# One chunk of turned h between embeddings and scores, normalised h1 in three places; the experts' first layer in float32, the last gathers divided

## What was changed

In the pair stage TensorE turns the first chunk of h of pair t+2 between the embeddings and the scores of pair t, and the other two where it turned all three. ScalarE normalises the first chunk of h1 ahead of the exponentials, the second behind them and the third where all three were. In the expert stage the first layer is one float32 matmul in place of three float32r matmuls; VectorE's split of weights and gathered rows goes away. The rows of the last expert are gathered in three portions (half, a quarter, a quarter) ahead of the additions of experts 4, 5 and 6, with a semaphore for each half; its second half is turned, and its logits taken, when the last half expert is reached.

```diff
@@ -222,11 +222,6 @@
 
         g = xs[:].rearrange("p s k n -> p (s k n)")[:, 0:RING * CH * D].rearrange("p (e c d) -> p e c d", e=RING, c=CH)
         gT = numbers[:, 0:2 * CH * 128].rearrange("p (k c n) -> p k c n", k=2, c=CH)
-        CT = CH * 128
-        gT_hi, gT_lo = [parts[:, k * 2 * CT:(k + 1) * 2 * CT].rearrange("p (k c n) -> p k c n", k=2, c=CH)
-                        for k in range(2)]
-        w1_hi, w1_lo = [parts[:, 4 * CT + k * 2 * F:4 * CT + (k + 1) * 2 * F].rearrange("p (k f) -> p k f", k=2)
-                        for k in range(2)]
         vexp = sb("vexp", [128, E, CH])
         val = sb("val", [128, E, CH])
         act1 = shared[:, :].rearrange("p (k f n) -> p k f n", k=2, f=FT)
@@ -344,11 +339,9 @@
         b_pl = sem("place_ready")
         b_ro = sem("rows_ready")
 
-        c_g = [sem("gathered_0"), sem("gathered_1"), sem("gathered_2")]
+        c_g = [[sem(f"gathered_{k}_half_{q}") for q in range(2)] for k in range(RING)]
         c_t = sem("gathered_turned")
         c_gT = sem("gT_ready")
-        c_hr = sem("gT_and_w1_rounded")
-        c_gp = sem("gT_and_w1_split")
         c_v = sem("val_logits_done")
         c_ve = sem("val_exp_done")
         c_va = sem("val_ready")
@@ -549,10 +542,15 @@
                     centre_router()
                     pe.wait_ge(s_wl, 2)
                     pe.wait_ge(s_ht0, 1)
-                for c in range(3):
-                    last = pe.matmul(B[par][:, c * XD:(c + 1) * XD], chunk(hT[:, par], c), turn_w[:],
-                                     start=True, stop=True)
-                last.then_inc(s_t0, 1)
+                turn_chunk(par, 0)
+
+            def turn_chunk(par, c):
+                return pe.matmul(B[par][:, c * XD:(c + 1) * XD], chunk(hT[:, par], c), turn_w[:],
+                                 start=True, stop=True)
+
+            def turn_h_on(par):
+                turn_chunk(par, 1)
+                turn_chunk(par, 2).then_inc(s_t0, 1)
 
             def turn_xn(t):
 
@@ -638,11 +636,14 @@
                 if there(t):
                     keys(t)
                     embed(t)
+                if there(t + 2):
+                    turn_h(t + 2, par)
+                if there(t):
                     scores(t)
                 if there(t + 3):
                     project(t + 3, 1 - par, 0)
                 if there(t + 2):
-                    turn_h(t + 2, par)
+                    turn_h_on(par)
                 if there(t):
                     turn_prob(t)
                 if there(t + 1):
@@ -775,16 +776,16 @@
                 lookup(e)
 
 
-            def turn_gathered(e):
-
-                pe.wait_ge(c_g[e % RING], 16 * CH * (e // RING + 1))
+            def turn_gathered(e, halves=(0, 1)):
+
                 if e == 0:
                     pe.wait_ge(b_ta, E // 2)
                 else:
                     pe.wait_ge(b_ro, min(e + LOOK - 1, E))
                     pe.wait_ge(c_gT, 2 * e)
                     pe.wait_ge(c_ve, e)
-                for q in range(2):
+                for q in halves:
+                    pe.wait_ge(c_g[e % RING][q], 16 * (CH // 2) * (e // RING + 1))
                     for c in range(4):
                         last = pe.transpose(B[q][:, c * 128:(c + 1) * 128], g[:, e % RING, 4 * q + c, :],
                                             ident_s[:])
@@ -800,15 +801,13 @@
 
             def expert_up(n):
                 e, q = n // 2, n % 2
-                pe.wait_ge(c_gp, e + 1)
+                pe.wait_ge(c_gT, n + 1)
                 for f in range(FT):
                     k = n * FT + f
-                    cols = slice(f * 128, (f + 1) * 128)
                     if k >= 4:
                         pe.wait_ge(c_ge, k - 3)
-                    product(pe, B[2 + k % 4][:, :], w1_hi[:, e % 2, cols], w1_lo[:, e % 2, cols],
-                            gT_hi[:, e % 2, 4 * q:4 * q + 4, :], gT_lo[:, e % 2, 4 * q:4 * q + 4, :],
-                            True, True).then_inc(c_up, 1)
+                    pe.matmul(B[2 + k % 4][:, :], w1_s[:, e, f * 128:(f + 1) * 128], gT[:, e % 2, 4 * q:4 * q + 4, :],
+                              start=True, stop=True).then_inc(c_up, 1)
 
             def expert_down(n):
                 e = n // 2
@@ -830,12 +829,16 @@
             val_logits(0)
             for n in range(2 * E):
                 ahead = n // 2 + 1 if n % 2 == 0 and n // 2 + 1 < E else None
+                if n == 2 * E - 1:
+                    turn_gathered(E - 1, (1,))
+                    val_logits(E - 1)
+                    expert_down(n - 1)
                 expert_up(n)
                 if ahead is not None:
-                    turn_gathered(ahead)
-                if n >= 1:
+                    turn_gathered(ahead, (0, 1) if ahead < E - 1 else (0,))
+                if 1 <= n < 2 * E - 1:
                     expert_down(n - 1)
-                if ahead is not None:
+                if ahead is not None and ahead < E - 1:
                     val_logits(ahead)
                 if n % 2 == 1 and n // 2 + LOOK < E:
                     lookup(n // 2 + LOOK)
@@ -880,15 +883,16 @@
                                           ACT.Identity, bias=bkq_s[0:DA, :])
                 last.then_inc(s_k, 1)
 
-            def normalise_h1(t, par):
-
-
-                act.wait_ge(s_sh, t + 1)
-                wait(act, s_xs[par], slot96(t - 2, par))
-                for c in range(3):
-                    last = act.activation(xm[:, par, c, :], h1[:, par, c, 0:D], ACT.Identity,
-                                          bias=shift[:, 1, c:c + 1], scale=rs2[:, 1, c:c + 1])
-                last.then_inc(s_xm, 1)
+            def normalise_h1(t, par, c):
+
+
+                if c == 0:
+                    act.wait_ge(s_sh, t + 1)
+                    wait(act, s_xs[par], slot96(t - 2, par))
+                last = act.activation(xm[:, par, c, :], h1[:, par, c, 0:D], ACT.Identity,
+                                      bias=shift[:, 1, c:c + 1], scale=rs2[:, 1, c:c + 1])
+                if c == 2:
+                    last.then_inc(s_xm, 1)
 
             def exps(t):
 
@@ -928,13 +932,18 @@
                     keep_k(t)
                 if there(t + 3):
                     round_x(t + 3, 1 - par, 1)
+                if there(t - 1):
+                    normalise_h1(t - 1, 1 - par, 0)
                 if there(t):
                     exps(t)
+                if there(t - 1):
+                    normalise_h1(t - 1, 1 - par, 1)
+                if there(t):
                     keep_side_T(t)
                 if there(t + 1):
                     keep_xnT(t + 1)
                 if there(t - 1):
-                    normalise_h1(t - 1, 1 - par)
+                    normalise_h1(t - 1, 1 - par, 2)
                 if there(t + 4):
                     round_x(t + 4, par, 0)
                 if isinstance(t, int) and t == -3:
@@ -1007,17 +1016,18 @@
             keep_table(2)
             keep_table(3)
 
-            def keep_gT(e):
+            def keep_gT(e, halves=(0, 1)):
                 if e >= 2:
-                    act.wait_ge(c_gp, e - 1)
+                    act.wait_ge(c_up, 2 * FT * (e - 1))
                     act.wait_ge(c_v, e - 1)
-                for q in range(2):
+                for q in halves:
                     act.wait_ge(c_t, 2 * e + q + 1)
                     act.copy(gT[:, e % 2, 4 * q:4 * q + 4, :], B[q][:].rearrange("p (c n) -> p c n", c=4)
                              ).then_inc(c_gT, 1)
-                act.wait_ge(c_v, e + 1)
-                act.activation(vexp[:, e, :], B[0][:, 0:CH], ACT.Exp, bias=ngmax[:, e:e + 1]
-                               ).then_inc(c_ve, 1)
+                if 1 in halves:
+                    act.wait_ge(c_v, e + 1)
+                    act.activation(vexp[:, e, :], B[0][:, 0:CH], ACT.Exp, bias=ngmax[:, e:e + 1]
+                                   ).then_inc(c_ve, 1)
 
             act.wait_ge(s_w2, 16 * NL)
             keep_gT(0)
@@ -1030,7 +1040,9 @@
                     act.activation(act1[:, n % 2, f, :], B[2 + k % 4][:, :], ACT.Gelu,
                                    bias=b1_s[:, n // 2, f:f + 1]).then_inc(c_ge, 1)
                 if n % 2 == 0 and n // 2 + 1 < E:
-                    keep_gT(n // 2 + 1)
+                    keep_gT(n // 2 + 1, (0, 1) if n // 2 + 1 < E - 1 else (0,))
+                if n == 2 * E - 2:
+                    keep_gT(E - 1, (1,))
 
         @block.vector
         def _(dve):
@@ -1412,18 +1424,6 @@
                 find_rows(e)
 
 
-            def split_inputs(e):
-
-                if e >= 2:
-                    dve.wait_ge(c_up, 2 * FT * (e - 1))
-                dve.tensor_copy(w1_hi[:, e % 2, :], w1_s[:, e, :])
-                dve.wait_ge(c_gT, 2 * e + 2)
-                dve.tensor_copy(gT_hi[:, e % 2], gT[:, e % 2]).then_inc(c_hr, 1)
-                dve.wait_ge(c_hr, e + 1)
```

(24 more changed lines are left out.)

## The computation

```python
h = concat([patches(x) @ W.T + b with cls, + pos_emb], txt)      # 128 x 176 x 128
xn = layernorm(h)
embs = relu(xn @ We1 + be1) @ We2 + be2
K, Q = split(relu(xn @ Wk1 + bk1) @ Wk2 + bk2)                   # 64 columns each
h = h + softmax(Q @ K.T) @ embs
xm = layernorm(h).reshape(22528, 128)
probs = softmax(xm @ Wr, axis=0)                                 # 8 experts, over all tokens
vals, idx = top_k(probs.T, 1024)                                 # each expert takes 1024 tokens
out_e = gelu(xm[idx] @ W1 + b1) @ W2 + b2                        # 128 -> 512 -> 128
h = h + zeros.at[idx].add(vals * out_e)
```

## Baseline

| what | us |
|---|---|
| median of three runs | 1050.72 |
| the profiled execution: its time | 1049.87 |
| the profiled execution: span of its trace | 1048.1 |
| PE (TensorE matmul) busy in the span | 902.3 (86%) |
| ACT (ScalarE) | 707.3 (67%) |
| DVE (VectorE) | 674.5 (64%) |
| POOL (GpSimd) | 659.1 (63%) |

### One profiled run, no edit

The page is one execution under the profiler, slowest core; times in us unless marked ns, Lnnn a source line. Parts: engine busy times, 40 slices in busy tenths (PEclk is TensorE's granted clock), DMA queues, the critical chain, the costliest instruction groups (busy, mean ns, idle before and its releaser), DMA issues.

```text
span 1048.1 us, 25115 instructions
## 1 busy us (share of the span) xinstructions
PE 902.3 (86%) x6808; PEld 867.2 (83%) x6808; DVE 674.5 (64%) x2358; ACT 707.3 (67%) x1705; POOL 659.1 (63%) x772
## 2 busy tenths in 40 slices
PE   3999999999999999999999999998544579976830
PEld 3999999999999999999999999998433368966730
DVE  4677777777777777777777777777466855422210
ACT  3688888888888888888888888886446145543310
POOL 4566767767667667667667667664100378888775
PEclk8899999999999999999999999999755579988875
DMA  6343343443443443433443433437210013222232
GB/s 196 88 123 109 110 125 105 111 125 106 116 119 105 118 120 105 118 117 105 121 116 104 129 106 104 130 103 230 70 32 0 21 51 42 41 41 41 34 33 25
DMA packets 108511, 99.35 MB, mean 95 GB/s; under 512 B 35263, under 2 KB 90047, under 8 KB 108223
## 3 DMA queue, kind: packets, MB, share of 16 engines
q1 hardware_dynamic: 96063, 90.36, 30.4%
q0 software_dynamic: 11264, 8.40, 5.8%
q10 hardware_dynamic: 1152, 0.20, 0.1%
HBM read 70.92 MB, written 27.98 MB: 94 GB/s over the span
## 4 chain that ended last, share of the span: by engine, by line
PE 68%; POOL 16%; issue 7%; DVE 5%; DMA 2%; SPq 1%; ACT 1%; DVEq 0%; POOLq 0%; ACTq 0%
PE bank L394 11%; PE bank L396 10%; PE bank L395 10%; POOL out L1539 9%; PE bank L590 8%; POOL xs L1529 5%; PE bank L600 5%; PE bank L553 4%; PE bank L633 4%; PE bank L625 3%; PE bank L629 3%; PE bank L561 2%; PE bank L603 2%; DVE reach L1252 1%; PE bank L611 1%
## 5 line engine op out<-in xcount | busy, mean ns | idle before, releaser
L1469 POOL TENSOR_TENSOR parts<-xs,parts 128x858 fp32r<-128x858 f32 x128 | 258.2, 2018 | 12.8 <-ACT parts L851 12.8
L394 PE MATMUL bank<-parts 128*128 128x286 f32 (+1 forms) x448 | 149.7, 334 | 15.5 <-POOL parts L1469 14.4
L396 PE MATMUL bank<-parts 128*128 128x286 f32 (+1 forms) x448 | 140.5, 314 | 0.0
L395 PE MATMUL bank<-parts 128*128 128x286 f32 (+1 forms) x448 | 140.1, 313 | 0.0
L868 ACT ACTIVATE shared<-bank,bup_s 128x352 f32<-128x352 f32 x256 | 133.9, 548 | 4.3 <-PE bank L396 4.3
L1474 POOL TENSOR_TENSOR parts<-shared,parts 128x352 fp32r<-128x352 f32 x64 | 61.0, 953 | 106.5 <-ACT parts L873 106.5
L1481 POOL TENSOR_TENSOR rs<-rs,half_s 128x3 f32<-128x3 f32 x128 | 118.7, 927 | 10.0
L1529 POOL DMA_INDIRECT xs<-xm_dram,row x64 | 63.8, 997 | 93.9 <-DVE row L1394 74.7
L851 ACT CAST parts<-xs 128x858 fp32r<-128x858 f32 x128 | 115.7, 904 | 7.4 <-PE bank L396 5.8
L1539 POOL DMA_INDIRECT out<-lg_y,row x64 | 104.4, 1631 | 26.0 <-issue 18.6
L901 ACT ACTIVATE shared<-bank,nmax 128x176 f32<-128x176 f32 x192 | 75.8, 404 | 47.5 <-DVE nmax L1101 45.6
(11 more groups left out here) (211 smaller groups left out, 2398.9 us busy)
## 6 DMA issues: line engine op xcount, KB each, us to landing
xs<-in_x SPq DMA_DIRECT2D x128, 429.0 KB, 3.3
w_s<-in_w SPq DMA_DIRECT2D x2, 2048.0 KB
out<-h SPq DMA_DIRECT2D x64, 56.0 KB
xm_dram<-xm SPq DMA_DIRECT2D x64, 56.0 KB
out<-h SPq DMA_DIRECT2D x64, 55.5 KB
xm_dram<-xm SPq DMA_DIRECT2D x64, 55.5 KB
shared<-in_txt SPq DMA_DIRECT2D x64, 32.0 KB, 3.0
out<-h SPq DMA_DIRECT2D x64, 32.0 KB
```

The source lines that it names most:

```text
L394: pe.matmul(to, w_lo, x_hi, start=start, stop=False)
L395: pe.matmul(to, w_hi, x_hi, start=False, stop=False)
L396: return pe.matmul(to, w_hi, x_lo, start=False, stop=stop)
L1469: pool.tensor_tensor(xs_lo[:, part, :], xs[:, par, part, :], xs_hi[:, part, :].bitcast(f32), ALU.subtract).then_inc(s_xl, 1)
```

## A guess before measuring

It took TensorE to bound the pair stage and GpSimd's queue of gathers and additions the last stage. Savings of 8 + 4 = 12 us gave about 1039 us; it predicted 1038 us, range 1026 to 1048.

## Measured

New time over old: 0.9828, so faster.

With the change the kernel takes 1032.59 us (median of four runs, 1030.68 to 1033.59), against 1050.55 us for the kernel before (four runs): the ratio is 0.9828, with a 95% interval of 0.9812 to 0.9844. It is faster by 18 us. The profiled execution after has a span of 1031.8 us, 16.3 us less than before.

A forecast was written before the change was run, and what follows sets the result against it.

The forecast's parts named there:

- 8 us in the pair stage: Pair stage: 0.13 us saved a step over 62 steps, 8 us in all.
- 4 us in the last stage: Last stage: two gather portions fill two landing waits of about 2.2 us each, 4 us saved.
- The chunk of turned h fills 0.1 us in front of the scores and frees the projection: Pair stage, TensorE: the moved chunk fills 0.1 us before the scores; projection no longer waits for its operands.
- The normalisations let ScalarE's rounding and relus start up to 0.8 us earlier: Pair stage, ScalarE: normalisations of 0.42 us fit its waits, so rounding and relus start up to 0.8 us earlier.
- most of that is slack for TensorE: Pair stage: most of ScalarE's start of up to 0.8 us earlier gains TensorE nothing.
- the term of 0.13 us a step: Pair stage: the saving counted for each step, 0.13 us over 62 steps, 8 us.
- The split of VectorE was off the path: Last stage: VectorE's split was off the path, so no saving was counted for removing it.
- The first layer's longer work on TensorE is hidden: Last stage: first layer goes from 2.83 to about 3.7 us a half, 14 us of TensorE work off the path.
- Two portions of the last expert's gathers fill two waits for landed additions, 4 us: Last stage, GpSimd: two gather portions of 2.5 us fill two landing waits, 2 x 2.2, 4 us saved.
- The strongest rival: Last expert's second half late, additions wait some 12 us, moved chunk only delays; about 1055 us; chance of slower 0.08.

The follow-up runs named there:

- run 64: Not a follow-up run: the words are part of "a step that is run 64 times", so no change or measured time belongs to them.

## Looking back

### Why the prediction was right, and where it was not

The forecast was 12 us less, 8 us in the pair stage and 4 us in the last stage, and 18 us were measured. The direction and both stages were right; two steps of the account were not: how much of ScalarE's earlier work TensorE would feel, and that VectorE's split cost nothing.

**The main cause** is the step of a pair, which fell from 11.17 to 10.92 us: from the first maximum to the last the trace shrinks by 12.9 of 16.3 us. TensorE is busy throughout this stage and had small waits in each step. Moving the chunk of turned h alone made the step 10.99 us and the kernel about 10 us faster; moving the normalisations alone made it 11.01 us and the kernel about 8 us faster. Together they give less than the sum, because both remove the same 0.10 us wait in front of the scores.

**The chunk of turned h fills 0.1 us in front of the scores and frees the projection: right.** On TensorE the distance from the start of the embeddings to what follows them went from 1.49 to 1.39 us, scores to projection from 0.85 to 0.77 us with the chunk alone.

**The normalisations let ScalarE's rounding and relus start up to 0.8 us earlier, and "most of that is slack for TensorE": wrong, and this is the step that failed in the larger term.** Measured from the start of the embeddings, rounding and relus came only 0.13 us earlier, and that was no slack: the normalisations alone were worth 0.16 us a step. ScalarE's rounding of the hidden halves held up VectorE's split, and with it, in VectorE's order, the queries that the scores wait for (ready 1.21 us behind the start of the embeddings in place of 1.34 us); and it held up the products of the keys, which went from 1.05 to 0.96 us. So the term of 0.13 us a step was mis-sized: it measured 0.25 us. The sum for the stage (8 us) came nearer than that, because the first maximum came 2.8 us later in the trace after, which leaves 10.1 us; that is luck, as the forecast had no such term. With the order before put back only in the fill (the first steps, in which the pipeline is not yet full) the first maximum came at 39.88 us in place of 42.44 us, but it was 41.86 us with the normalisations alone, which leave the fill as before, so the share of the order is not shown.

**"The split of VectorE was off the path": wrong.** Nobody waited long for its result, but it slowed GpSimd's DMA issues, and those are the path; the forecast put this at nothing. With the float32 layer alone the last stage went from 220.8 to 215.9 us and the issues fell by 5.0 us; with the whole change and the split still done, its result unread, the issues rose by 5.2 us and the kernel took 1035.29 us. The Trainium skill states this on its page "SBUF — State Buffer", section "Who interferes with whom": a VectorE copy or cast in a two-port mode locks out GpSimd, which then cannot write descriptors. The trace agrees for the cast (a gather's issue of 0.94 us took 1.29 us). Of operations on two tensors in SBUF the section says two things: that they contend with a GpSimd instruction that reads SBUF, and that in a probe they did not stall a DMA, for a reason that it calls inferred. Here a subtraction of two SBUF tensors did lengthen a gather's issue (from 0.94 to 1.56 us), and the measurement decides.

**The first layer's longer work on TensorE is hidden: nearly right.** It took 3.44 us for a half expert in place of 2.83 us (forecast about 3.7), hidden except at the start, where the first additions waited 3.4 us for their results in the trace after. With the float32 layer alone they waited 0.7 us, and so they did with the whole change and the old order in the fill, which has the same expert stage as the kernel after. What differs is TensorE's clock there: from 20 to 26 us behind the first gather the granted clock was 0.50 in the trace after, the lower of its two levels (1.2 of 2.4 GHz), as in the 20 us before, and 0.74 and 0.76 in those two.

**Two portions of the last expert's gathers fill two waits for landed additions, 4 us: right in its mechanism.** GpSimd's waits went from three of 2.5 us (2.2 us each by the forecast) to one; before they were, in total, times, longest:

```profile
POOL out L1539 <- DMA out<-lg_y,row: 7.4, 3, 2.5
```

With the gathers undivided and the rest of the change in place the last stage was 2.4 us longer, and the kernel took 1035.16 us; two traces with the higher clock at the start of the stage, the float32 layer alone and the whole change with the old order in the fill, differ by 3.9 us there (215.9 and 212.0 us).

**That 4 us for the last stage lies near the 5.6 us of the trace is in part luck.** GpSimd's waits for landed additions fell by 4.9 us, as forecast in kind. Its issues got 4.2 us shorter and its first additions waited 3.4 us; the forecast had neither, and they nearly cancel. Where the clock rose sooner, the stage took 212.0 us, 8.8 us less than before.

**The strongest rival, that the last expert's second half comes so late that its additions wait by some 12 us, did not happen.** TensorE was indeed slow after its idle 15.5 us (the router's logits took 3.57 us at a granted clock of 0.50, where they take 1.84 us at 1.00), but the results were ready at 1014.0 us for additions that began at 1016.84 us. It came within 3 us of counting.

### What to carry to other kernels

Where an engine is busy throughout, list the distances between the starts of its groups and compare them with the densest pace: 0.1 us in a step that is run 64 times is 6 us. Follow a wait back through the other engines' order before calling earlier work there slack. And ask of every VectorE operation beside GpSimd's indirect DMAs not only who waits for its result, but which issue runs beside it.

### What the runs showed of the hardware that was not expected

A subtraction of two SBUF tensors on VectorE lengthens a GpSimd DMA issue that starts while it runs: in the kernel before an addition issued at 984.88 us took 2.49 us, where 1.56 us is usual, while a subtraction of 128x1024 ran from 984.72 to 985.94 us.

```profile
984.72 1.22 DVE L1424 TENSOR_TENSOR parts<-numbers,parts 128x1024 fp32r<-128x1024 f32 x1
984.88 2.49 POOL L1539 DMA_INDIRECT out<-lg_y,row  x1 [0.30 <-issue]
```

The same is seen after, beside a multiplication of 128x512, in the timeline:

```profile
1002.96 1.56 POOL L1539 DMA_INDIRECT out<-lg_y,row  x1 [0.31 <-issue]
...
1004.77 0.69 DVE L1444 TENSOR_TENSOR lg_y<-lg_y,val 128x512 f32<-128x512 f32 x1
1004.82 2.07 POOL L1539 DMA_INDIRECT out<-lg_y,row  x1 [0.30 <-issue]
```

Both issues ended 1.43 us after VectorE was done (987.37 and 985.94; 1006.89 and 1005.46), so they seem to have waited for it and then run nearly in full. In the eight traces 43 additions were issued with at least 0.2 us of such a subtraction or multiplication still to run: 41 of them ended 1.43 to 1.49 us after it. In the other two VectorE's instruction and the issue started within 0.03 us of each other, and the issue took 1.56 and 1.62 us. Beside the addition of the bias on VectorE, which has one of its two inputs in PSUM, 18 of 19 issues took 1.55 to 1.64 us.

The float32 layer (3.44 us for a half expert) costs only 1.22 times the three float32r products of high and low parts (2.83 us), before the split of the parts is counted. The Trainium skill's page "FP8 and Floating Point Precision", section "TensorE Precision Notes", gives float32 four passes; by these rows it is 3.44 / (2.83 / 3) = 3.6 float32r products, near to that.
